# Linear attention: the two terms of K's feature summed on GpSimd, V multiplied once per tile, and a new placement of all steps

### What does this kernel compute?

```python
# layer 1, attention (16 heads of 16)
Q = _heads(x @ wq.T + bq, B, S)
K = _heads(x @ wk.T + bk, B, S)
V = _heads(x @ wv.T + bv, B, S)
Q = jax.nn.elu(Q) + 1.0
K = jax.nn.elu(K) + 1.0
KV = jnp.einsum('bhsd,bhse->bhde', K, V)
QKV = jnp.einsum('bhsd,bhde->bhse', Q, KV)
K_sum = jnp.sum(K, axis=-2)
QK_sum = jnp.einsum('bhsd,bhd->bhs', Q, K_sum)
out = QKV / (QK_sum[..., None] + 1e-08)
return out @ wo.T + bo
```

### What was edited?

GpSimd adds the two terms of K's feature (`k_sum`) between ScalarE's exponential and TensorE's product, and TensorE multiplies V by the sum, so `kv_sum` has 2 matmuls a tile where it had 4. All 32 tiles take this path, since `k_by` returns "POOL"; the way over VectorE that the diff also contains is issued for no tile, and Q's feature is computed as before. One small VectorE instruction fills a column of constants in the setup. All tables of slots are new (four of them are shown).

```diff
+def k_by(m, t):
+
+    return "POOL"
+
+
+def q_by(m, n):
+
+    return "POOL"
+
+
+def k_count(by, m, t):
+
+    return sum(k_by(b, i) == by for b in range(m + 1) for i in range(NT if b < m else t + 1))
+
...
-A_K = of((51, 53, 58, 60, 79, 80, 83, 86),
-    (51, 55, 58, 60, 78, 80, 84, 87),
-    (51, 56, 57, 59, 76, 79, 82, 87))
+A_K = of((51, 54, 58, 60, 78, 80, 83, 86),
+    (51, 55, 58, 60, 78, 80, 85, 87),
+    (51, 56, 57, 58, 76, 76, 84, 88))
...
+G_K = of((51, 57, 58, 58, 80, 85, 85, 87),
+    (52, 56, 59, 60, 81, 82, 87, 88),
+    (53, 58, 59, 61, 86, 88, 91, 94))
...
-P_KVS = of((54, 54, 57, 57, 83, 83, 85, 86),
-    (57, 59, 60, 62, 83, 84, 86, 88),
-    (56, 57, 60, 60, 86, 88, 88, 90))
...
+P_KVS = of((53, 57, 57, 57, 83, 83, 85, 86),
+    (55, 58, 60, 63, 84, 84, 86, 88),
+    (53, 57, 60, 60, 87, 87, 89, 92))
...
-P_OUT = of((99, 106, 111, 115),
-    (101, 105, 111, 116),
-    (135, 140, 144, 145))
...
+P_OUT = of((99, 106, 111, 116),
+    (103, 106, 111, 116),
+    (126, 136, 136, 144))
...
@@ -790,7 +815,8 @@
                 if m or t >= 2:
                     act.wait_ge(kv_acc, 8 * m + t - 1)
                 nc.scalar.activation(k_all[:, 1, t % 2, :], bank[:, 0:H], ACT.Relu, scale=-1.0).then_inc(km_done, 1)
-                nc.scalar.activation(k_all[:, 0, t % 2, :], bank[:, 0:H], ACT.Relu)
+                if k_by(m, t) != "DVE":
+                    nc.scalar.activation(k_all[:, 0, t % 2, :], bank[:, 0:H], ACT.Relu)
                 nc.scalar.activation(vx[:, t % 2, :, 0:P], bank[:, H:2 * H].rearrange("p (c m) -> p c m", c=KC),
                                      ACT.Copy).then_inc(kv_read, 1)
                 act.wait_ge(km_done, 8 * m + t + 1)
...
+            def k_sum(m, t):
+                if k_by(m, t) != "POOL":
+                    return
+                pool.wait_ge(ke_done, 8 * m + t + 1)
+                nc.gpsimd.tensor_tensor(out=k_all[:, 0, t % 2, :], in0=k_all[:, 0, t % 2, :], in1=k_all[:, 1, t % 2, :],
+                                        op=ALU.add).then_inc(kp_done, 1)
...
@@ -1547,7 +1616,13 @@
                 mm(bank[:, :], xs1[:, 1, t * P:(t + 1) * P], wkv_sb[:, 1, :], start=False, stop=True).then_inc(kv_ps, 1)
 
             def kv_sum(m, t):
-                pe.wait_ge(ke_done, 8 * m + t + 1)
+                by = k_by(m, t)
+                if by == "DVE":
+                    pe.wait_ge(kd_done, k_count(by, m, t))
+                elif by == "POOL":
+                    pe.wait_ge(kp_done, k_count(by, m, t))
+                else:
+                    pe.wait_ge(ke_done, 8 * m + t + 1)
                 both = pz[:, 0:KC * (P + 1)]
                 if t == 0:
 
@@ -1560,10 +1635,11 @@
                     pe.wait_ge(kv_kept, m + 1)
                     mm(both, ident, kv_half[:, :], start=True, stop=False)
 
+                terms = 2 if by == "PE" else 1
                 for c in range(KC):
-                    for term in range(2):
+                    for term in range(terms):
                         last = mm(kv_cols[c], k_all[:, term, t % 2, c * P:(c + 1) * P], vx[:, t % 2, c, :], start=False,
-                                  stop=(t % (NT // 2) == NT // 2 - 1 and c == KC - 1 and term == 1))
+                                  stop=(t % (NT // 2) == NT // 2 - 1 and c == KC - 1 and term == terms - 1))
                 last.then_inc(kv_acc, 1)
 
             def q_proj(m, n):
@@ -1742,7 +1818,7 @@
              chan[:, None] // DK == np.arange(HPC)[None, :],
              a["L0_attn_A_log"].reshape(KC * NQ, CB, NSB, SB).transpose(1, 3, 0, 2).reshape(P, -1), by_chunk(w_in), step]
     small += [by_chunk(a[k]) for k in ("L0_attn_b_dt_out", "L0_attn_D", "L1_attn_bq", "L1_attn_bo")]
```

More of the change, by code:

```diff
@@ L42 @@
 RAW1 = FT1 * H
-SMALL = (P, CB, P, HPC, KC * NQ * NSB, KC * (RANK + 2 * NS), H, 5 * KC)
+SMALL = (P, CB, P, HPC, KC * NQ * NSB, KC * (RANK + 2 * NS), H, 6 * KC)
 SMALL_W = sum(SMALL)
@@ L77 @@
-A_HIGH1 = of((54, 63, 63, 66, 76, 78, 83, 89, 94, 95, 101, 107),
-    (60, 61, 67, 69, 76, 76, 85, 90, 94, 98, 105, 107),
-    (54, 62, 67, 70, 72, 84, 86, 88, 98, 112, 119, 128))
+A_TANH0 = of((0, 3, 6, 8, 11, 17, 21, 27, 28, 31, 33, 35, 37, 49, 54, 59),
+    (0, 5, 8, 12, 14, 20, 24, 28, 32, 38, 42, 44, 47, 50, 56, 59),
+    (0, 5, 7, 12, 13, 18, 24, 28, 31, 35, 44, 45, 47, 50, 56, 57))
+A_GATE0 = of((5, 19, 30, 46),
+    (7, 19, 38, 54),
+    (6, 17, 38, 52))
+A_HIGH0 = of((4, 9, 11, 14, 25, 28, 30, 34, 45, 51, 60, 62),
+    (1, 11, 17, 17, 27, 30, 40, 45, 48, 50, 60, 62),
+    (1, 9, 13, 20, 26, 30, 35, 45, 48, 52, 59, 61))
@@ L80 @@
+A_TANH1 = of((53, 58, 61, 66, 73, 74, 81, 87, 89, 94, 97, 103),
+    (55, 58, 61, 68, 74, 75, 81, 86, 91, 93, 98, 104),
+    (53, 61, 63, 64, 70, 72, 80, 85, 92, 97, 99, 117))
+A_HIGH1 = of((55, 62, 63, 67, 77, 77, 82, 90, 94, 96, 102, 106),
+    (60, 62, 64, 69, 76, 76, 89, 90, 93, 96, 105, 105),
+    (54, 62, 68, 70, 72, 84, 85, 90, 97, 108, 123, 127))
 A_NORM0 = of((-32, -32, 1, 1),
-    (-33, -31, 3, 3),
-    (-28, -27, -2, 3))
-A_PARTS0 = of((-27, -24, 2, 7),
+    (-32, -29, 3, 3),
+    (-32, -28, 2, 3))
@@ L84 @@
+A_PARTS0 = of((-27, -24, 2, 6),
     (-25, -23, 5, 6),
-    (-26, -24, 8, 12))
+    (-25, -22, 8, 12))
 A_LOW = of((-20, 10),
[L87 to L96, removed]
+    (-21, 13),
+    (-19, 14))
+A_SP = of((-16, -11, 15, 16),
+    (-16, -12, 15, 18),
+    (-16, -11, 17, 19))
+A_EXP = of((-11, 19),
+    (-11, 21),
+    (-10, 22))
+A_LN = of((-7, 23),
+    (-8, 24),
@@ L129 @@
-G_RSTD0 = of((-44, 1),
+    (44, 45, 65, 66))
+A_NORM1 = of((45, 45, 73, 73),
+    (47, 47, 74, 74),
+    (47, 47, 70, 71))
+A_PARTS1 = of((46, 48, 74, 77),
+    (48, 49, 75, 76),
+    (48, 48, 72, 73))
+A_K = of((51, 54, 58, 60, 78, 80, 83, 86),
+    (51, 55, 58, 60, 78, 80, 85, 87),
+    (51, 56, 57, 58, 76, 76, 84, 88))
+V_K = of((56, 56, 59, 60, 79, 82, 85, 85),
+    (50, 53, 60, 69, 78, 82, 82, 85),
+    (52, 53, 59, 68, 73, 78, 78, 88))
+G_K = of((51, 57, 58, 58, 80, 85, 85, 87),
+    (52, 56, 59, 60, 81, 82, 87, 88),
+    (53, 58, 59, 61, 86, 88, 91, 94))
@@ new lines @@
+V_Q = of((78, 78, 93, 103),
+    (76, 76, 89, 94),
+    (68, 84, 98, 100))
+A_KEEP = of((60,),
+    (62,),
+    (61,))
+A_Q = of((64, 73, 91, 93),
+    (64, 73, 89, 92),
+    (63, 74, 93, 94))
+A_BACK = of((95, 98, 104, 108),
+    (94, 96, 98, 108),
+    (104, 108, 109, 118))
+G_GATE0 = of((7, 20, 35, 54),
+    (11, 23, 43, 55),
+    (10, 24, 42, 58))
+G_LOW0 = of((3, 10, 12, 14, 27, 28, 30, 36, 46, 51, 62, 62),
+    (5, 13, 19, 22, 29, 31, 41, 46, 50, 55, 60, 62),
+    (2, 14, 16, 24, 30, 31, 42, 44, 49, 54, 63, 64))
@@ L130 @@
+G_LOW1 = of((60, 65, 65, 72, 77, 80, 87, 91, 97, 101, 105, 107),
+    (60, 65, 68, 70, 81, 86, 90, 92, 95, 100, 106, 107),
+    (60, 66, 76, 78, 79, 88, 93, 97, 107, 111, 112, 116))
+G_RSTD0 = of((-44, 0),
     (-40, 2),
-    (-32, -4))
-G_RSTD1 = of((44, 71),
+    (-32, 0))
+G_RSTD1 = of((45, 72),
     (47, 73),
[L134 to L141, removed]
+    (46, 76))
@@ L142 @@
+G_PART0 = of((-26, -21, 25, 27),
+    (-20, -18, 24, 28),
+    (-16, -13, 27, 29))
+G_PART1 = of((47, 49, 76, 78),
+    (51, 53, 77, 78),
+    (51, 53, 81, 85))
+G_ATTN = of((8, 18, 38, 48),
     (5, 11, 46, 46),
     (5, 11, 46, 46))
[L144 to L160, removed]
+G_STEP = of((-6, -5, 25, 27),
+    (-6, -6, 25, 36),
+    (-6, 8, 26, 37))
+G_Q = of((70, 75, 92, 96),
+    (70, 77, 91, 92),
+    (71, 89, 95, 98))
@@ new lines @@
+V_GATE0 = of((3, 5, 10, 12, 14, 20, 24, 29, 30, 33, 34, 37, 45, 52, 57, 61),
+    (1, 8, 9, 14, 16, 22, 26, 30, 34, 39, 45, 46, 49, 54, 57, 61),
+    (2, 7, 9, 13, 15, 21, 26, 29, 33, 37, 45, 46, 48, 53, 57, 60))
+V_TIMES0 = of((4, 10, 13, 14, 25, 29, 30, 34, 37, 45, 57, 62),
+    (1, 9, 14, 17, 27, 30, 34, 45, 46, 50, 58, 61),
+    (2, 10, 13, 16, 27, 29, 33, 45, 46, 49, 58, 61))
+V_GATE1 = of((54, 61, 63, 67, 75, 76, 82, 89, 92, 96, 100, 105),
+    (56, 60, 62, 69, 75, 76, 85, 90, 92, 95, 102, 106),
+    (55, 61, 67, 72, 72, 83, 83, 88, 99, 112, 118, 128))
@@ L161 @@
+V_DOWN = of((35, 37, 66, 69),
     (35, 38, 66, 69),
-    (36, 38, 64, 68))
-V_WEIGHTS = of((0, 0, 0, 2, 3, 4, 10, 14, 16),
+    (35, 38, 64, 69))
+V_WEIGHTS = of((0, 0, 0, 3, 3, 4, 10, 13, 16),
     (0, 0, 1, 3, 6, 6, 9, 14, 16),
@@ L166 @@
 A_SUM0 = of((-48, -48, 0, 0),
-    (-47, -46, -4, -2),
-    (-46, -46, -12, -11))
+    (-48, -46, -5, -4),
+    (-44, -36, -12, -12))
 G_MEAN0 = of((-45, 0),
-    (-44, -3),
-    (-36, -8))
+    (-45, -3),
+    (-35, -4))
 A_SQUARE0 = of((-44, -44, 0, 0),
[L173 to L177, removed]
-A_SQUARE1 = of((43, 43, 72, 72),
[L179 to L183, removed]
@@ L184 @@
-V_OUT = of((101, 108, 112, 118),
-    (105, 108, 112, 118),
[L186 to L195, removed]
+    (-45, -42, -1, 1),
+    (-33, -33, -2, -1))
+G_MEAN1 = of((43, 72),
+    (46, 72),
+    (44, 73))
+A_SQUARE1 = of((43, 43, 72, 72),
+    (46, 46, 72, 72),
+    (46, 46, 68, 68))
@@ L196 @@
+V_ADD_Y = of((20, 37, 50, 65),
+    (18, 33, 51, 67),
+    (18, 33, 50, 64))
```

(124 more changed lines are left out.)

63 lines of the change are left out of this document (2 added, 61 removed).

### Where does the old version spend its time?

The page is one execution under the profiler, slowest core; times in us unless marked ns, Lnnn a source line. Parts: engine busy times, 40 slices in busy tenths (PEclk is TensorE's granted clock), DMA queues, the critical chain, the costliest instruction groups (busy, mean ns, idle before and its releaser), DMA issues.

```text
span 781.8 us, 11044 instructions
## 1 busy us (share of the span) xinstructions
PE 679.9 (87%) x3066; PEld 296.4 (38%) x3066; DVE 640.1 (82%) x836; ACT 581.4 (74%) x1289; POOL 586.5 (75%) x539
## 2 busy tenths in 40 slices
PE   4437559688979899999989999999899999898998
PEld 2111113224424444435424454334335543353573
DVE  3999798999888988889989998889899999972131
ACT  4775676698999965788999875898999747665630
POOL 2577698999879895797979896888988985943231
PEclk9997568889999999999999999999999999999999
DMA  9742246144424250536342524335141615000001
GB/s 323 194 135 59 80 106 137 30 137 104 111 47 111 58 140 19 127 90 150 79 93 74 132 57 92 102 92 151 28 112 55 162 30 132 15 13 1 1 1 54
DMA packets 40770, 71.04 MB, mean 91 GB/s; under 512 B 3907, under 2 KB 10374, under 8 KB 40710
## 3 DMA queue, kind: packets, MB, share of 16 engines
q1 hardware_dynamic: 38406, 66.15, 33.9%
q10 hardware_dynamic: 2304, 4.20, 1.4%
HBM read 32.06 MB, written 4.72 MB: 47 GB/s over the span
## 4 chain that ended last, share of the span: by engine, by line
PE 48%; ACT 19%; issue 12%; DVE 10%; POOL 9%; DMA 1%; ACTq 0%; DVEq 0%; SPq 0%; POOLq 0%
PE pa L1410 13%; POOL b_ring L995 5%; DVE xr L1187 4%; PE y L1492 4%; PE pz L1511 3%; PE px L1624 3%; PE px L1547 3%; PE pz L1507 2%; PE px L1620 2%; PE px L1544 2%; PE pz L1565 2%; ACT junk L686 2%; ACT xr L634 2%; DVE prod L1201 2%; PE px L1597 1%
## 5 line engine op out<-in xcount | busy, mean ns | idle before, releaser
L995 POOL TENSOR_TENSOR b_ring<-dtb,bc 128x512 f32<-128x512 f32 x256 | 323.9, 1280 | 39.3 <-DVE xr L1187 28.5
L634 ACT ACTIVATE xr<-dtb,small 128x512 f32<-128x512 f32 x256 | 176.4, 691 | 38.7 <-DVE prod L1201 29.9
L1187 DVE TENSOR_TENSOR_SCAN xr<-xr,carry,b_ring 128x512 f32<-128x512 f32 x128 | 163.9, 1281 | 13.1 <-ACT xr L634 12.9
L1187 DVE TENSOR_TENSOR_SCAN xr<-xr,b_ring 128x512 f32<-128x512 f32 x128 | 156.6, 1224 | 20.9 <-ACT xr L634 14.6
L1201 DVE TENSOR_TENSOR prod<-xr,bc 128x512 f32<-128x512 f32 x256 | 172.5, 674 | 0.8 <-PE y L1492 0.7
L1410 PE MATMUL pa<-wide,q_w 128*128 128x512 f16 (+1 forms) x384 | 98.1, 388 | 9.4 <-ACT th L668 3.1
L1014 POOL TENSOR_TENSOR hid_raw<-th,hid_raw 128x512 f16<-128x512 f32 (+1 forms) x48 | 55.4, 1157 | 42.2 <-ACT hid_raw L672 42.1
L1492 PE MATMUL y<-prod,small 128*32 128x512 f32 x512 | 74.6, 657 | 6.1 <-DVE prod L1201 6.1
L1410 PE MATMUL pa<-xh,q_up 128*128 128x512 f16 x128 | 51.9, 405 | 25.9 <-DVE th L1207 23.3
L1008 POOL TENSOR_TENSOR hid<-th,hid 128x512 f16<-128x512 f32 x48 | 55.6, 1159 | 23.6 <-ACT hid L659 23.6
L1221 DVE SCALAR_TENSOR_TENSOR th<-th,pa 128x512 f32<-128x512 f32 (+1 forms) x48 | 32.6, 679 | 39.8 <-ACT th L668 20.3
(11 more groups left out here) (199 smaller groups left out, 1254.2 us busy)
## 6 DMA issues: line engine op xcount, KB each, us to landing
bc<-bc_scratch SPq DMA_DIRECT2D x64, 256.0 KB, 3.1
dtb<-dt_sb SPq DMA_DIRECT2D x64, 256.0 KB, 4.3
dtb<-dtu SPq DMA_DIRECT2D x64, 256.0 KB, 4.8
xtok<-in_x_tok SPq DMA_DIRECT2D x8, 512.0 KB, 5.7
xc<-in_x_cm SPq DMA_DIRECT2D x8, 512.0 KB, 6.4
out_cm<-xc ACTq DMA_DIRECT2D x16, 256.0 KB, 2.1
wide<-in_w SPq DMA_DIRECT2D x2, 704.0 KB, 12.0
hid_raw<-in_w_up SPq DMA_DIRECT2D x1, 1024.0 KB, 7.8
```

Source lines behind the costliest of these rows:

```text
L634: nc.scalar.activation(xr[:, n % RING, :], dtb[:, 0, slot, :], ACT.Exp, scale=a_neg[:, k:k + 1]).then_inc(a_done, 1)
L995: nc.gpsimd.tensor_tensor(out=b_ring[:, n % BRING, :], in0=dtb[:, 1, slot, :], in1=bc[:, 0, nb, :], op=ALU.mult).then_inc(b_done, 1)
L1187: nc.vector.tensor_tensor_scan(out=bank, data0=bank, data1=b_ring[:, n % BRING, :], initial=carry[:, v:v + 1] if j else 0.0, op0=ALU.mult, ...
```

### What were the times without the change?

| | |
|---|---|
| median of 3 runs | 784.6 us |
| profiled execution, its own time | 783.38 us |
| its span | 781.8 us |
| mean granted TensorE clock | 0.962 of full speed |
| PE (TensorE matmul) busy | 679.9 us, 87%, 3066 instructions |
| DVE (VectorE) busy | 640.1 us, 82%, 836 instructions |
| ACT (ScalarE) busy | 581.4 us, 74%, 1289 instructions |
| POOL (GpSimd) busy | 586.5 us, 75%, 539 instructions |
| chain of work that ended last | PE 48%, ACT 19%, issue 12%, DVE 10%, POOL 9%, DMA 1% |

### Faster or slower?

New time over old: 1.0111, so slower.

The changed kernel takes 793.33 us (median of 4 runs, 792.15 to 793.50), the kernel before 784.75 us (median of 4 runs, 782.61 to 785.44): the ratio is 1.0111, with a 95% interval of 1.0089 to 1.0133. It is slower by 1.1%, some 9 us, where 777 us was forecast.

A forecast was written before the change was run, and what follows sets the result against it. It took TensorE, the fullest engine, to bound the kernel: of 14 to 17 us freed, 6 to 10 come back, so 784.6 - 8 = 776.6, said as 777 us, with a range of 766 to 787 us.

The forecast's parts named there:

- TensorE bounds the kernel: Middle stretches: TensorE, busy 189.10 and 193.49 of 200 us, is fullest, so time taken from it largely comes off the end.
- 6 to 10 us back: Whole kernel, last batch's tail included: of 14 to 17 us freed on TensorE, the scan's ring takes part.
- the new places: All slot tables: the new places by themselves were taken as neutral to slightly helpful, with no size given.
- the sum's link: ScalarE over GpSimd to TensorE: covered by other matmuls if the placement leaves slots between; no cost given.
- The rival that the prediction named: GpSimd's 20 us of sums delay the scan, TensorE repays 14 to 17: up to 5 us slower, 790 us; slower chance 0.12.
- The V product was to shrink by 14 to 17 us: TensorE's V product: half removed, 0.45 to 0.55 us a tile over 32 tiles, about 4 us per batch.
- GpSimd's sum was put at 0.64 us: GpSimd's added 128x256 f32 sum per tile: half of a 1.28 us product, 20 us over 32 tiles, 5 us per batch.

### Why was the prediction wrong?

It said that TensorE bounds the kernel, since it was busy 189 to 193 of each 200 us, so that time taken from it should largely come off the end; it counted 6 to 10 us back. That step failed, and it carried the sum. With half of the V product left out and nothing else changed, no sum and no new places, TensorE was busy for 10.4 us less and the kernel only 4.3 us faster (780.67 us, ratio 0.9945, interval 0.9927 to 0.9964); VectorE got through no more in the middle, and the last scan started only 1.4 us earlier. A share of 95% busy had been read as the limit. The waits of ScalarE, VectorE and GpSimd for each other in the scan's steps stayed as long as before (31.2, 25.8 and 28.6 us against 29.9, 27.5 and 28.5 us), and what TensorE was freed of became idle time in the main. That this ring of waits sets the pace is inferred from these waits; no kernel shortened it.

Two further steps failed, terms put at nothing without a row, and together they are the main cause of the outcome: the new places cost time, and so does the sum's link. Each makes the kernel slower when timed alone. The old computation at the new places took 797.83 us (1.0172), the new computation at the old places 790.07 us (1.0075), both together 793.33 us (1.0111); they do not add, so there is no single share for either.

The new places were taken as neutral to slightly helpful. With the old computation they cost 1.7%. With the sum kept, the new places of the scan phase make the kernel slower by 0.73 to 0.75% (5.7 to 5.9 us), in both pairs of kernels that differ in these places only (790.07 against 794.50 us, and 787.04 against 793.33 us); the new places of the end bring back some 0.4%.

The new link from ScalarE over GpSimd to TensorE was taken as covered by other matmuls. It was not: GpSimd idled 14.9 us for ScalarE's exponential ahead of the sums, and TensorE 12.2 us for the sums, where it had idled 4.7 us for the exponential before the change. First the kernel before, ahead of its V product (us, times):

```profile
  ACT k_all L797: 4.7, 4
```

These are the changed kernel's rows for the sum and for the V product, with their waits:

```profile
L1641 PE MATMUL pz<-vx,k_all x128: 272/275/378, 176.6 to 753.1; 128*128 128x129 f32 x128
L823 ACT ACTIVATE k_all<-k_all x32: 423/428/450, 172.8 to 750.8; 128x256 f32<-128x256 f32 x32
L1048 POOL TENSOR_TENSOR k_all<-k_all x32: 713/726/738, 173.3 to 751.3; 128x256 f32<-128x256 f32 x32
...
  ACT k_all L823: 14.9, 12
  POOL k_all L1048: 12.2, 11
```

The price depends on where the sum stands. At the old places, with the sums close behind ScalarE's exponentials, it is 1.3% (from 0.9945 without the sum to 1.0075 with it), more than twice what the halved product brings; at the new ones nothing that shows (1.0167 without it, 1.0111 with it). One path from the old kernel to the changed one is thus -0.55% for the V product, +1.30% for the sum at the old places, -0.39% for the new places of the end and +0.75% for those of the scan phase: +1.11%. Taken in another order the shares come out otherwise.

The rival that the prediction named, that the sum holds up GpSimd's own scan products, is real: at 192 us GpSimd waited 2.31 us for ScalarE's exponential with two of the scan's products behind it, and around that point the scan of the changed kernel fell 2.7 us further behind, that of the same places without the sum 0.3 us. But its sum, 20 us of GpSimd work less TensorE's gain, leaves out the places, so it is luck that its 790 us lie near the measured 793.

The sizes of the work itself were nearly right. The V product was to shrink by 14 to 17 us. Its records together took 33.85 us before and 19.60 us in the changed kernel, 14.2 us less; but TensorE's busy time as a whole fell by only 10.3 us (679.9 to 669.6), since its other groups took up the rest, for a reason that was not looked into. GpSimd's sum was put at 0.64 us and 20 us in all, by half of a 128x512 product. It took 0.726 us (median), 32 times 23.2 us, and the engine's busy time rose by 23.0 us.

Within the scan phase part of the cost goes with TensorE's clock. With the new places TensorE waits in short gaps ahead of 150 us, and its granted clock then is 0.50 for 17 us (0.80 on average there before the change). Between the scan's units 48 and 60 of 256 the scan falls 3.4 to 3.9 us behind in all four kernels with that stretch. With the same places and some of TensorE's groups there issued twice, the clock was 1.00 in that window and the lag 0.2 us. The clock thus accounts for some 3 us in the traces. That this comes off the time is not shown: the median was 788.91 us instead of 793.33, but the intervals (1.0056 to 1.0119 against 1.0089 to 1.0133) overlap, and extra work also shifts the order of waits. What the rest of the placement costs, above all after unit 160, stays open.

### What carries over to other kernels?

Before work is taken from the busiest engine, run the kernel with that work simply left out: one such run would have shown some 4 us at stake, not the 6 to 10 us counted on, and here a link of two more waits cost more than that. A placement is a change of its own and has to be timed without the rest; here it cost more (1.7% with the old computation) than the computation it was made for could bring (0.55%), and pieces of two placements put together by batch ran slower (797.95 and 799.84 us) than either whole. Where an engine waits in many short gaps, look at TensorE's granted clock in the windows that follow.

### What was unexpected of the hardware?

More work on TensorE did not measurably lengthen the kernel: with 48 records more, 788.91 us against 793.33 us, and the clock in the window from 150 to 167 us 1.00 against 0.50. The mean clock of a run says little, however: the four runs of the changed kernel had 0.931, 0.947, 0.926 and 0.953 and spans of 790.5, 791.6, 791.8 and 791.9 us. Much of what moves it is in the setup, where the changed kernel had 13.7 and 20.5 us at the lower level between 20 and 58 us and its first scan started just 0.7 us later than before; the kernel with the new scan phase and the old end had none there, started 0.1 us later than before, and still took 794.50 us. So the mean hides in which stretch the clock falls.

GpSimd's 128x256 f32 add took 0.726 us where its 128x512 product took 1.282 us, which is 57% of the time for half of the elements. Also, some kernels scatter far more than others: 784.5 to 794.6 us in ten executions with the sum at the old places, against 778.6 to 781.3 us in five without it and 792.2 to 793.5 us in four of the changed kernel; why was not found.
